# Rotary scores with cosine and sine blocks stacked on 128 rows

## What was changed

The cosine block and the sine block of one head are stacked on all 128 rows, and one matmul per head takes both. VectorE writes its products to one of four new tiles, and SyncE moves the four quarters with four transfers to the stacked layout. The turned keys are stacked in the same way, made by three operations on GpSimd in place of six. Some `rotary` and `turn` steps stand elsewhere in the programs. Cut to its core:

```diff
+STAGES = 4
-        cos_sin_k = sb("cos_sin_k", [P, 4, LK], F32)
+        cos_sin_k = sb("cos_sin_k", [P, 2, LK], F32)
-        key_turns = sb("key_turns", [P, B, 2, LK], F32)
+        key_turns = sb("key_turns", [P, B, LK], F32)
+        turned_queries = [sb(f"turned_queries{n}", [P, 2, 2, S], F32) for n in range(STAGES)]
...
+            def pair_up(k):
+                b, n = divmod(k, 4)
+                sp.wait_ge(rotary_turned, k + 1)
+                if b >= 2 and n == 0:
+                    sp.wait_ge(scores_done, 2 * b - 2)
+                for e in range(2):
+                    for c in range(2):
+                        sp.dma_start(rotary_q[b % 2][half(c), e, 2 * n:2 * n + 2, :],
+                                     turned_queries[k % STAGES][half(e), c, :, :]).then_inc(rotary_paired[k % STAGES], 16)
...
+            sp.wait_ge(stack_ternary_ready, L)
+            sp.wait_ge(stack_sums_ready, L)
+            for k in range(4 * B):
+                pair_up(k)
...
             def turn(k):
                 dve.wait_ge(rotary_done, k + 1)
+                if k >= STAGES:
+                    dve.wait_ge(rotary_paired[k % STAGES], 64 * (k // STAGES))
                 for c in range(2):
-                    last = nc.vector.tensor_tensor(rotary_q[b % 2][:, c, 2 * n:2 * n + 2, :],
+                    last = nc.vector.tensor_tensor(turned_queries[k % STAGES][:, c, :, :],
                                                    rotary_bank(k).rearrange("p (m s) -> p m s", m=2),
                                                    cos_sin_q[:, c:c + 1, :].to_broadcast([P, 2, S]), ALU.mult)
...
 # VectorE's program
             factors(1, 10)
+            turn(7)
             sums(1)
...
             add_attn(0)
-            turn(7)
             feed_forward_sums(0)
...
             add_attn(2)
+            turn(8)
             feed_forward_sums(1)
-            turn(8)
-            feed_forward_sums(2)
             turn(9)
             turn(10)
+            turn(11)
+            feed_forward_sums(2)
+            turn(12)
             feed_forward_thresholds()
-            turn(11)
...
             less_max(4)
-            turn(12)
+            turn(13)
             add_attn(3)
-            turn(13)
...
             def rope_scores(i, part):
                 if part == 0:
-                    pe.wait_ge(rotary_turned, 4 * b + 4)
+                    for paired in rotary_paired:
+                        pe.wait_ge(paired, 64 * (4 // STAGES) * (b + 1))
...
                 for r in range(4 * part, 4 * part + 4):
-                    for n in range(2):
-                        for m in range(2):
-                            last = nc.tensor.matmul(bank(3 + m)[:, LK * r:LK * (r + 1)], rotary_q[b % 2][half(m), n, r, pos],
-                                                    key_turns[half(m), b, n, :], start=False, stop=n == 1 and r == H // 2 - 1)
+                    for m in range(2):
+                        last = nc.tensor.matmul(bank(3 + m)[:, LK * r:LK * (r + 1)], rotary_q[b % 2][:, m, r, pos], key_turns[:, b, :],
+                                                start=False, stop=r == H // 2 - 1)
...
 # TensorE's program
             turn_stack(1, 7)
+            rotary(5)
             rope_scores(1, 0)
-            rotary(5)
...
             rope_scores(1, 1)
+            rotary(6)
             turn_stack(1, 8)
-            rotary(6)
...
             turn_probs(0, 1)
+            rotary(7)
             values(0, 0)
...
             turn_stack(1, 10)
-            rotary(7)
...
             turn_probs(3, 1)
+            rotary(11)
+            values(3, 0)
+            values(3, 1)
+
+            nope_scores(4)
             pe.wait_ge(ff_sums_ready, 1)
             nc.tensor.matmul(bank(1)[:, 0:4], ones[:], ff_sums[:], start=True, stop=True).then_inc(ff_totals_ready, 1)
-            values(3, 0)
-            rotary(11)
-
-            scores(4)
             rotary(12)
-            values(3, 1)
+            rope_scores(4, 0)
+            rope_scores(4, 1)
             rotary(13)
```

More of the change, by code:

```diff
@@ L62, in build @@
         stack_w_f32 = arena_a[:, :].rearrange("p (l c) -> p l c", l=L)
-        rotary_q = [a[:, :].rearrange("p (n m s) -> p n m s", n=2, s=S) for a in (arena_a, arena_o)]
+        rotary_q = [a[:, :].rearrange("p (e m s) -> p e m s", e=2, s=S) for a in (arena_a, arena_o)]
         wo = arena_o[:, :].rearrange("p (h d) -> p h d", h=H)
@@ L135, in build @@
         absorbed_values_flat = absorbed_values[:, :, :, :].rearrange("p b m d -> p (b m d)")
-        rot_products = part(absorbed_values_flat, (B * H // 2 - 4) * D, 4, B * LK)
+        rot_products = part(absorbed_values_flat, (B * H // 2 - 4) * D, 2, B * LK)
         raw_rot_keys = part(absorbed_values_flat, (B * H // 2 - 6) * D, 2, B * LK)
@@ L200, in build @@
         rotary_turned = sem("rotary_turned")
+        rotary_paired = [sem(f"rotary_paired{n}") for n in range(STAGES)]
         scores_done = sem("scores_done")
@@ L372, in key_copy @@
                     if b == B - 1 and j == 0:
-                        act.wait_ge(krot_ready, 2)
+                        act.wait_ge(krot_ready, 1)
                     last = nc.scalar.copy(absorbed_values[:, b, 2 * j:2 * j + 2, :], key_bank(n).rearrange("p (m d) -> p m d", m=2))
@@ L647, in rotate_keys @@
                     pool.wait_ge(latent_kv_copied, 2)
[L648 to L652, removed]
-                    return
[L654 to L658, removed]
+                if n < 2:
+                    nc.gpsimd.tensor_tensor(rot_products[:, n, :].rearrange("p (b k) -> p b k", b=B),
+                                            raw_rot_keys[:, n, :].rearrange("p (b k) -> p b k", b=B),
+                                            cos_sin_k[:, n:n + 1, :].to_broadcast([P, B, LK]), ALU.mult).then_inc(rot_in, 1)
+                    return
+                pool.wait_ge(rot_in, 2)
+                nc.gpsimd.tensor_tensor(key_turns[:, :, :],
+                                        rot_products[:, 0, :].rearrange("p (b k) -> p b k", b=B),
+                                        rot_products[:, 1, :].rearrange("p (b k) -> p b k", b=B), ALU.add).then_inc(krot_ready, 1)
             def normalize(i):
@@ L670, in _ @@
                 next_floor(0, s)
-                if s in (2, 3, 4, 5, 8, 9):
-                    rotate_keys((2, 3, 4, 5, 8, 9).index(s))
+                if s in (2, 3, 4):
+                    rotate_keys(s - 2)
             for s in range(9):
@@ L835, in turn @@
             def turn(k):
-                b, n = divmod(k, 4)
                 dve.wait_ge(rotary_done, k + 1)
+                if k >= STAGES:
+                    dve.wait_ge(rotary_paired[k % STAGES], 64 * (k // STAGES))
                 for c in range(2):
-                    last = nc.vector.tensor_tensor(rotary_q[b % 2][:, c, 2 * n:2 * n + 2, :],
+                    last = nc.vector.tensor_tensor(turned_queries[k % STAGES][:, c, :, :],
                                                    rotary_bank(k).rearrange("p (m s) -> p m s", m=2),
@@ L1317, in rope_scores @@
                 if part == 0:
-                    pe.wait_ge(rotary_turned, 4 * b + 4)
+                    for paired in rotary_paired:
+                        pe.wait_ge(paired, 64 * (4 // STAGES) * (b + 1))
                     if i == 0:
-                        pe.wait_ge(krot_ready, 2)
+                        pe.wait_ge(krot_ready, 1)
                 for r in range(4 * part, 4 * part + 4):
-                    for n in range(2):
-                        for m in range(2):
-                            last = nc.tensor.matmul(bank(3 + m)[:, LK * r:LK * (r + 1)], rotary_q[b % 2][half(m), n, r, pos],
-                                                    key_turns[half(m), b, n, :], start=False, stop=n == 1 and r == H // 2 - 1)
+                    for m in range(2):
+                        last = nc.tensor.matmul(bank(3 + m)[:, LK * r:LK * (r + 1)], rotary_q[b % 2][:, m, r, pos], key_turns[:, b, :],
+                                                start=False, stop=r == H // 2 - 1)
                 if part == 1:
@@ L1624 @@
         "rope_q": np.stack([np.tile(cos, (4, 1)), np.tile(sin, (4, 1))], axis=1),
-        "rope_k": np.stack([np.tile(np.concatenate([u, v]), (2, 1)) for u, v in ((ck, ck), (-sk, sk), (ck, -ck), (sk, sk))],
-                           axis=1),
+        "rope_k": np.stack([np.concatenate([ck, ck, sk, sk]), np.concatenate([-sk, sk, ck, -ck])], axis=1),
         "key_index": -np.tile(np.arange(LK, dtype=np.float32), 2)[:, None] - LOOKBACK / 2,
```

## The computation

```python
x = x + attn_stack(layernorm(x), W)                 # 8 quantised layers
q_c = q @ W_dq                                      # latent queries, 96 wide
q_rope = rope((q_c @ W_qr).reshape(b, lq, H, R))    # H = 16 heads, R = 64
k_rope = rope(kv_c @ W_kr)                          # one for all heads
# rope(x) = concat([x1 * cos - x2 * sin, x1 * sin + x2 * cos])
scores = (q_nope @ k_nope + q_rope @ k_rope) / sqrt(HD + R)
attn = softmax(where(k_ids <= seg and k_ids >= seg - 8, scores, -1e30))
x = x + (attn @ v) @ W_o
x = x + w3(sigmoid(w1 x) * (w2 x))                  # ternary weights
```

## Where the time went without the edit

| | before |
|---|---|
| time, median of 2 runs | 241.76 us (241.3 to 242.23) |
| profiled execution, its own time | 240.98 us |
| its span | 239.2 us |
| TensorE busy (matmuls) | 211.6 us, 88% |
| TensorE busy (weight loads, overlapping) | 147.9 us, 62% |
| VectorE busy | 176.4 us, 74% |
| ScalarE busy | 115.7 us, 48% |
| GpSimd busy | 37.0 us, 15% |
| mean granted TensorE clock | 0.971 |

### Profiler output for the unedited kernel

The page is one execution under the profiler, slowest core; times in us unless marked ns, Lnnn a source line. Parts: engine busy times, 40 slices in busy tenths (PEclk is TensorE's granted clock), DMA queues, the critical chain, the costliest instruction groups (busy, mean ns, idle before and its releaser), DMA issues.

```text
span 239.2 us, 4161 instructions
## 1 busy us (share of the span) xinstructions
PE 211.6 (88%) x1568; PEld 147.9 (62%) x1568; DVE 176.4 (74%) x445; ACT 115.7 (48%) x228; POOL 37.0 (15%) x82
## 2 busy tenths in 40 slices
PE   7578875888999989989998999999899979699994
PEld 2444352455776866766858787887787837245553
DVE  1888874998998287895767989999867686646552
ACT  2478766455767375452671720217060634944330
POOL 2025403231011003040040200030303030000000
PEclk9999979999999999999999999999859999979999
DMA  6999500090000000000000000000000000000022
GB/s 205 390 379 414 151 0 0 0 342 23 1 3 0 3 0 3 0 0 3 0 1 3 1 0 3 0 3 0 3 1 0 3 0 0 0 0 3 0 87 88
DMA packets 5987, 12.64 MB, mean 53 GB/s; under 512 B 880, under 2 KB 3696, under 8 KB 5456
## 3 DMA queue, kind: packets, MB, share of 16 engines
q1 hardware_dynamic: 5312, 11.77, 13.6%
q10 hardware_dynamic: 656, 0.62, 0.9%
HBM read 11.34 MB, written 1.05 MB: 52 GB/s over the span
## 4 chain that ended last, share of the span: by engine, by line
PE 44%; DVE 30%; ACT 10%; issue 10%; DMA 2%; POOL 1%; POOLq 1%; DVEq 0%; SPq 0%
PE bank L1324 8%; PE bank L1378 7%; PE bank L1353 4%; PE bank L1214 4%; PE bank L1396 4%; ACT above_magic L397 3%; PE bank L1308 3%; DVE peak L761 3%; DVE arena_o L840 2%; PE bank L1343 2%; PE bank L1294 2%; DVE arena_u L864 2%; DMA xs<-x 2%; DVE ssum L871 2%; DVE arena_a L840 2%
## 5 line engine op out<-in xcount | busy, mean ns | idle before, releaser
L397 ACT ACTIVATE above_magic<-bank,round_factor 128x256 f32<-128x256 f32 x56 | 23.5, 472 | 22.7 <-DVE round_factor L779 22.4
L1353 PE MATMUL bank<-absorbed_values,arena_u 128*128 128x256 f32 x128 | 30.8, 391 | 0.0
L761 DVE TENSOR_REDUCE peak<-bank 128x2 f32<-128x512 f32 x28 | 19.2, 684 | 11.6 <-PE bank L1214 11.4
L1353 PEld LDWEIGHTS bank<-absorbed_values,arena_u 128*128 128x128 f32 x128 | 24.4, 197 | 3.3 <-ACT arena_u L441 0.2
L1214 PE MATMUL bank<-stack_w,rows_T 128*128 128x256 f16 x144 | 22.0, 282 | 4.8 <-DVE rows_T L785 2.5
L663 POOL TENSOR_TENSOR arena_u<-arena_u,srec 128x1024 f32<-128x1024 f32 x8 | 15.2, 1904 | 63.6 <-DVE srec L872 63.6
L1378 PE MATMUL bank<-rows_T,stack_w 128*128 128x512 f16 (+1 forms) x96 | 23.2, 395 | 0.0
L637 POOL TENSOR_TENSOR floor_product<-peak_floor,round_factor 128x2 f32<-128x2 f32 x28 | 8.7, 311 | 80.5 <-DVE round_factor L779 71.2
L1214 PEld LDWEIGHTS bank<-stack_w,rows_T 128*128 128x128 f16 x144 | 12.6, 100 | 13.6 <-DVE rows_T L785 6.3
L441 ACT COPY arena_u<-bank 128x512 f32<-128x512 f32 x16 | 9.4, 585 | 19.4 <-PE bank L1343 19.4
L1294 PE MATMUL bank<-latent_qT,wqr 96*128 96x256 f32 x64 | 17.2, 391 | 0.7 <-ACT latent_qT L431 0.7
(11 more groups left out here) (131 smaller groups left out, 384.5 us busy)
## 6 DMA issues: line engine op xcount, KB each, us to landing
arena_a<-w_attn SPq DMA_DIRECT2D x8, 256.0 KB, 7.5
arena_o<-w_o SPq DMA_DIRECT2D x2, 1024.0 KB, 13.0
arena_k<-w SPq DMA_DIRECT2D x1, 1408.0 KB, 6.6
arena_k<-w_ukqT SPq DMA_DIRECT2D x1, 1280.0 KB, 8.8
xs<-x SPq DMA_DIRECT2D x4, 256.0 KB, 7.5
out<-xs SPq DMA_DIRECT2D x8, 128.0 KB, 1.8
arena_k<-w SPq DMA_DIRECT2D x1, 640.0 KB, 6.8
row_high<-seg SPq DMA_DIRECT2D x1, 512.0 KB, 9.5
```

The costliest lines, as they stand in the source:

```text
L397: last = nc.scalar.activation(above_magic[:, i, :], src, ACT.Identity, scale=round_factor[:, i:i + 1], bias=MAGIC)
L761: nc.vector.tensor_reduce(peak[:, t], src, axis=AX.X, op=ALU.max, apply_absolute_value=True).then_inc(peaked[g], 1)
L1353: last = nc.tensor.matmul(bank(7)[:, 0:D], probs_T[i % 2][:, P * m:P * (m + 1)], absorbed_values[:, i // 2, m, :], start=m == 0, stop=m == ...
```

## Measured

Change in run time: +12.5%.

| | before | after |
|---|---|---|
| time, median | 239.21 us (10 runs) | 273.04 us (11 runs) |
| ratio, 95% interval | | 1.125 (1.117 to 1.133) |
| profiled execution, its span | 240.98, 239.2 us | 274.26, 272.5 us |
| TensorE busy | 211.6 us | 234.7 us |
| span less TensorE busy | 27.6 us | 37.8 us |

The kernel became 12.5% slower. (A ratio compares the faster runs of each kernel, for the kernel after those of 267.7 and 268.4 us, while its trace is of a run of 274.3 us.) TensorE has 256 matmul records fewer, and is busy 23 us longer. The page of the kernel after, cut: span, busy time of each engine, TensorE's granted clock over 40 slices, and the chain that ended last, by engine and by line.

The account below looks back on a forecast made before the run. The prediction took TensorE to be on the path, with rotary products 8% of 239.2 us. It summed 241.8 - 1.2 (stacked products) + 3 (last batch's transfers) = 243.5 us, range 237.5 to 248.5.

Parts of the forecast that it names:

- That the stacked products save little: TensorE's rotary products: 32 records at 0.11 us, 3.5 us a tile against 3.68; saves 1 to 1.5 us over eight tiles.
- The cost of the transfers: Moving the turned queries after VectorE's turn: 2.5 to 4 us for 512 KB; about 3 us added to the path.
- That the reordering covers the transfers in the first three batches: First three batches of rotary queries: moved steps hide the 2.5 to 4 us of transfers, so the path doesn't grow there.
- The new order: Moved steps in the programs: expected to cover the first three batches' transfers, with no cost of their own in the sum.
- The last batch: turn(15) keeps its place and the product after it already waits 0.80 us for VectorE; path grows by about 3 us.

## Review

### Why the prediction was wrong

The main cause of the 12.5% is the way through the transfers. Four for each `turn` of four heads, issued one after the other by SyncE at 0.64 us each, don't keep up with VectorE; TensorE waits for them three times, 9.8 us in all, and is then granted half the clock for long stretches, so that it is busy 234.7 us where it was 211.6. With the transfers left out and the order of the third batch as before, the kernel with stacked products took 240.48 us beside 240.12 (ratio 0.992); with nothing but the transfers put in, 271.86 us (1.129).

- *That the stacked products save little* was right. The prediction read from loads of whole-row f32 weights, 0.11 us apart, that 32 records would cost nearly what 64 did, and gave 1 to 1.5 us for it. With the stacked products alone the kernel took 236.46 us beside 239.52, ratio 0.995, and a tile's 32 records took 3.79 us against 3.68 for 64. The Trainium skill, "TensorE: Matmul & The Clock Gate", section "LDWEIGHTS (loading the stationary operand)", states that the time of a load goes by its columns and not by its rows, and its figure for 128 columns comes to an estimate of 107 ns. The trace agrees for whole rows, with 0.11 us; the loads of 64 rows came 57 ns apart, which that rule alone doesn't give, and which fits two loads side by side, as the prediction read them.
- *The cost of the transfers* was the step that failed: 3 us were put down for it in the sum, and put in alone the transfers cost 31 us (271.86 against 240.48). The time of one was taken from its bytes, 2.5 to 4 us for 512 KB, read from a store and a load of one issue each; the issues had no price. (The 512 KB are four heads, not the pair of heads that the prediction names.) But 512 KB came in four issues, and those of a batch in sixteen: 16 x 0.64 = 10.2 us of SyncE's queue for a batch, against four turns that VectorE spreads over 7 us. From the end of the last turn to the first product it was 6.65 us in the first batch (77.05 to 83.70). With one issue for the same bytes, straight across the rows, the wait there vanished, the clock there stayed full, and the kernel took 260.21 us.
- *That the reordering covers the transfers in the first three batches* fell with it: TensorE waited 2.73 us in the first batch and 2.60 us in the third. Only the second was covered.
- *The new order* was counted as free. Without transfers it costs 7%: a ratio of 1.067 with it against 0.992 without. VectorE then waits 3.78 us for a rotary product ahead of the three ternary weight blocks, the row maxima behind these come late, and TensorE waits 5.13 us for them. Beside the transfers this cost doesn't show (1.125 with the new order, 1.129 with the old).
- *The last batch* was right in kind and too small: 3 us were forecast, the wait ahead of its first products was 4.48 us, and these then took 7.06 us in place of 4.68.
- *The clock* was left out, and is the larger share: 23 us of longer busy time beside 10 us of more idle time. Between the traces of the two kernels that differ in the transfers alone (spans of 239.5 and 270.3 us) it is 20.4 beside 10.4 us. In every trace the clock fell behind each of TensorE's waits for one of the new transfers. That it falls behind waits, and not through the transfers' traffic or the stacked products alone, is seen from four sides: in the kernel after it was still 1.00 while the first batch's transfers moved (78.44 to 83.70 us, DMA share 0.79) and 0.60 in the 9.1 us behind the wait (DMA share 0.01); with the same bytes in one issue the first batch didn't wait and kept full clock (1.00 from 82.96 to 95.92 us); with no transfers at all it fell behind the order's 5.13 us wait; with products of 64 rows behind a transfer's wait it fell as well (7.10 us a tile). A wait's length alone doesn't decide it: behind a wait of 2.61 us for ScalarE at 40 us the kernel before kept 1.00 (39 to 46 us), and behind one of 0.80 us at 169 us it fell to 0.72 (169 to 181 us).

Open: in the stretch from 118.8 to 139.0 us of the kernel after the clock is 0.66 with no transfer waited for; a wait of 2.23 us for ScalarE stands ahead of it. With the transfers and the old order the clock fell there too; with one issue, without transfers, and with products of 64 rows beside all four transfers, it stayed full behind the same wait. So for this stretch, 5.5 us of the 33.3, the stacked products together with the transfers are not ruled out, and no run told why. The first 78 us are 2.3 us longer in this trace than before, with a clock of 0.72 and 0.60 from 15 to 25 us where it was 1.00; the kernel without transfers and with the old order also started its first scores 3.4 us late in its trace and was not slower.

### What to carry to other kernels

Price a transfer between on-chip tiles by the count of issues on its queue first, here 0.64 us each, then by its landing time, and add up all that a stage must issue before its last one. The Trainium skill, "DMA: Bandwidth & Descriptors", section "Rules for kernel authors", advises one transfer of 128 partitions rather than two of disjoint halves; the runs agree: with four quarter transfers the kernel took 1.125 of the time before, with one of the same bytes 1.083, the order of the steps being the new one in both. That one transfer doesn't make the stacked layout, so it shows the price, and as it stands it is no remedy. Halving the number of matmuls brought next to nothing (ratio 0.995), since weight loads of half the rows had come at twice the pace. And waits put ahead of a TensorE that was busy for 88% of the span cost more than their own length: between the two kernels that differ in the transfers alone, 10.4 us of more idle time came with 20.4 us of longer busy time.

### What the runs showed of the hardware

- 32 weight loads of 128 x 128 f32, each with a matmul of 64 columns, took 3.68 to 3.79 us; 64 loads of 64 x 128 f32 with the same columns took 3.68 to 3.79. The half-row loads came at twice the pace.
- One issue of a transfer between on-chip tiles held SyncE's queue for 0.60 us, and the next followed 0.64 us after it began. 128 KB then landed in 2.3 to 2.4 us (medians, from the issue on), 512 KB in one issue in 3.1 to 3.2 us.
- Behind TensorE's waits of 2.3 to 5.4 us in the attention, for a transfer or for VectorE's maxima, the granted clock fell to its lower level (1.2 of 2.4 GHz) for long stretches: a mean of 0.54 in the 21 us behind the wait of 2.60 us in the kernel after, tiles of 7.06 to 7.10 us against 3.68 to 3.79. Behind a wait of 2.6 us for ScalarE, ahead of the attention, it stayed at 2.4 GHz in the traces of before and after.
